# The second gate computed from the attention's products, and its routing placed among the attention's steps

### What is the reference?

```python
def ffn(x, gate_w, expert_w):                      # (512, 8), (8, 512, 512)
    gate_logits = jnp.einsum('bsh,he->bse', x, gate_w)
    top_vals, top_idx = jax.lax.top_k(gate_logits, 2)
    probs = jax.nn.softmax(top_vals, axis=-1)
    w_e = jnp.einsum('bsk,bske->bse', probs, jax.nn.one_hot(top_idx, 8))
    expert_out = jnp.einsum('bsh,eho->bseo', x, expert_w)
    return jnp.einsum('bseo,bse->bso', expert_out, w_e)

def attn(x, Wqk_w, Wqk_b, Wv_w, Wv_b, Wo_w, Wo_b): # HEAD_DIM 64, H 8, E 8
    qk = (x @ Wqk_w.T + Wqk_b).reshape(b, n, H, E, 2)
    q, k = transposed(qk[..., 0]), transposed(qk[..., 1])
    v = transposed((x @ Wv_w.T + Wv_b).reshape(b, n, H, E))
    attn = softmax(einsum('bhqd,bhkd->bhqk', q, k)) / 8.0
    out = einsum('bhsl,bhlv->bhsv', attn, v)       # back to (b, n, 64)
    return out @ Wo_w.T + Wo_b

x = x + 0.5 * ffn(layernorm(x), gate_w, expert_w)
x = x + attn(layernorm(x), ...)
x = x + 0.5 * ffn(layernorm(x), gate_w, expert_w)
```

### What does the change do?

The gate's weights (8 columns) stand beside the projection weights, so that the attention's projections of the normalised tile give `xn2 @ gate` as well. Divided by the attention's reciprocal deviation, that is the gate of the tile before the attention. What the attention adds, `out @ Wo + bo`, gives its part through `gate_o` (Wo and its bias times the gate), in one small product of each tile with `ot`. The sum is `logit_sum`. The second gate has no turned tiles and no products of its own any more. Its routing runs in the steps 3 to 8 of the attention, in pieces by head; only the last quarter's placement follows the attention. Its buffers lie where the low parts of the last three experts' weights were, so these experts are loaded again and their low parts computed again in the second expert stage. The statistics, scales, normalised rows and stores of the second gate also move into the attention's steps.

In the first gate the expert loads are issued by GpSimd and no longer by ScalarE, the weights are turned before the inverse product of the third quarter, and the fillers (products that nobody reads) around the last quarter are 4, 14 and 10 in the place of 12, 12 and 10.

```diff
+LENT = E - 3
+QK = 3 * HD + E
...
@@ SyncE
             gate(1)
+            sp.wait_ge(R[1]["used"], QUARTERS)
+            load_again(0)
+            for b in range(GR):
+                sp.wait_ge(G_store[1][b], 16 * (T // GR))
+            load_again(1)
+            sp.wait_ge(R[1]["wexp"], 1)
+            load_again(2)
             ffn(1)
@@ GpSimd
+            constants_8(0)
             for q in range(QUARTERS):
-                gate_scales(0, q)
+                gate_scales(0, q, QT)
+                load_expert(2 * q)
+                load_expert(2 * q + 1)
...
+                if j == 0:
+                    constants_8(1)
+                if has(j, -1):
+                    gate_scales(1, j - 1, B)
...
-            for q in range(QUARTERS):
-                gate_scales(1, q)
-                if q == 0:
-                    pool.wait_ge(A["pv"], H * BATCH)
-                    constants_8()
             ffn(1)
@@ ScalarE
-                        if k == 0:
-                            for e in LOADS[i]:
-                                load_expert(e)
...
+                    if has(lo, -2) and h in (0, 1):
+                        normalised(1, B * (j - 2) + h)
...
-            gate_1[1](2)
+            for b in range(B):
+                normalised(1, T - B + b)
             ffn(1)
@@ VectorE, expert stage
+                    if k == 1 and LENT <= g + 1 < E:
+                        low_parts(g + 1, s_again[g + 1 - LENT], s_lo_again)
@@ VectorE, step of the attention
+                    if h == 0:
+                        if has(lo, -2):
+                            add_logits(j - 2)
+                        if lo in (4, 6):
+                            place_rank((j - 4) // 2)
+                            place_tiles((j - 4) // 2)
+                        if lo in (5, 7):
+                            collect((j - 5) // 2)
+                        if lo == BATCH:
+                            place_after(2)
+                    if lo in (3, 5, 7):
+                        q = (j - 3) // 2
+                        if h == 1:
+                            choose_top(q)
+                        if h == 2:
+                            choose_index(q)
+                        if h == 3:
+                            choose_mask(q)
+                    if lo in (4, 6):
+                        q = (j - 4) // 2
+                        if h == 1:
+                            place_slots(q)
+                        if h == 3:
+                            place_spot(q)
+                        if h == 5:
+                            place_hot(q)
+                        if h == 6:
+                            place_after(q)
+                    if lo == 7:
+                        if h == 5:
+                            place_rank(2)
+                            place_tiles(2)
+                        if h == 6:
+                            place_slots(2)
+                            place_spot(2)
+                        if h == 7:
+                            place_hot(2)
+                    if lo == BATCH and h == 3:
+                        collect(2)
+                    if lo == BATCH and h == 5:
+                        add_logits(BATCH - 1)
+                        choose_top(3)
+                        choose_index(3)
+                        choose_mask(3)
...
+                        if b == 0:
+                            dve.wait_ge(A["rstd"], f + 1)
+                            nc.vector.reciprocal(dev[:], rstd_a[:, f % 2, :]).then_inc(A["dev"], 1)
+                        dve.wait_ge(A["dev"], f + 1)
+                        nc.vector.tensor_scalar(logit_sum[:, B * f + b, :], bank[b][:, 3 * HD:QK], dev[:, b:b + 1], None,
+                                                ALU.mult).then_inc(A["base"], 1)
...
+                    if tail and h == 7:
+                        dve.wait_ge(A["x2"], B * t + B)
+                        stats(G[1], B * t, B, mv[:, B * t:B * t + B], bstat_1)
...
+            def add_logits(i):
+
+                dve.wait_ge(A["m_out"], i + 1)
+                dve.wait_ge(A["base"], B * i + B)
+                mine = logit_sum[:, B * i:B * i + B, :]
+                nc.vector.tensor_tensor(mine, mine, bank[OF_GATE[i]][:, GATE_AT:GATE_AT + B * E].rearrange("p (b e) -> p b e", e=E),
+                                        ALU.add).then_inc(A["logit"], 1)
...
+            place(3)
+            end()
+            ffn(1, scatter_rows, weights)
@@ TensorE
+            def of_attention(t):
+
+                for b in range(B):
+                    at = GATE_AT + b * E
+                    mm = nc.tensor.matmul(bank[OF_GATE[t]][:, at:at + E], ot[:, b, :], gate_o[:], start=True, stop=True)
+                mm.then_inc(A["m_out"], 1)
...
+                        if lo == BATCH:
+                            of_attention(t)
                         for b in (1, 0):
                             nc.tensor.matmul(bank[(3, 0)[b]][:], ot[:, b, :], wo_b[:], start=True, stop=True).then_inc(A["proj"], 1)
...
                         if lo == BATCH:
-                            gate_1[1](0)
+                            inverse(2)
+                            fill(2, bank[7])
...
-                            mm = nc.tensor.matmul(bank[b][:, 0:3 * HD], xn2t[b][:, c * P:(c + 1) * P], wqkv[:, c, :],
+                            mm = nc.tensor.matmul(bank[b][:, 0:QK], xn2t[b][:, c * P:(c + 1) * P], wqkv[:, c, :],
...
+                    if lo == 7 and h == 4:
+                        prefix(2)
+                    if tail and h == 7 and lo < BATCH:
+                        pe.wait_ge(A["x2"], B * t + B)
+                        if lo in (3, 5):
+                            prefix((j - 3) // 2)
+                        if lo in (4, 6):
+                            inverse((j - 4) // 2)
+                        of_attention(t)
...
-            gate_1[0](2)
-            gate_1[0](3)
-            gate_1[2](2)
+            fill(4, bank[7])
+            prefix(3)
+            fill(14, bank[7])
+            inverse(3)
+            fill(10, bank[7])
             ffn(1)
```

More of the change, by code:

```diff
@@ L149, in build @@
         s_const = sem("s_const")
-        s_nat, s_bo, s_qb, s_gw = sem("s_nat"), sem("s_bo"), sem("s_qb"), sem("s_gw")
+        s_nat, s_qb, s_gw = sem("s_nat"), sem("s_qb"), sem("s_gw")
+        s_again = [sem(f"s_again{e}") for e in range(LENT, E)]
+        s_lo_again = sem("s_lo_again")
         s_gsum, s_gc = sem("s_gsum"), sem("s_gc")
@@ L158, in sems @@
             return [{n: sem(f"{stage_name}{k}_{n}") for n in names} for k in range(2)]
-        G = sems("gate", "bn", "stat", "eps", "rstd", "shift", "neg", "xn", "tr", "xt", "mm", "by_e", "logit")
+        G = sems("gate", "bn", "stat", "eps", "rstd", "shift", "neg", "xn")
+        turn = {n: sem("turn_" + n) for n in ("tr", "xt", "mm", "by_e", "logit")}
         G_store = [[sem(f"store{k}{b}") for b in range(GR)] for k in range(2)]
-        R = sems("route", "step", "mask", "pref", "wexp", "same", "hot", "used", "src", "off")
+        R = sems("route", "step", "mask", "pref", "wexp", "same", "hot", "used", "took", "sum", "src", "off")
         F = sems("ffn", "tr", "hi", "lo", "mm", "y")
@@ L411, in high_part, with normalised @@
                 nc.scalar.copy(w_hi[:, at:at + WH], w_raw[:, at:at + WH]).then_inc(s_w_hi, 1)
[L413 to L418, removed]
+            def normalised(k, t):
+                act.wait_ge(G[k]["neg"], t // (QT, B)[k] + 1)
+                if t >= GR:
+                    act.wait_ge(G_store[k][t % GR], 16 * (t // GR))
+                nc.scalar.activation(stored[k][t % GR], xres[:, t, :], ACT.Identity,
+                                     bias=shifts[:, t:t + 1], scale=rstd[:, t:t + 1]).then_inc(G[k]["xn"], 1)
@@ L419, in turned, with gate @@
+            def gate():
+                for t in range(T):
+                    act.wait_ge(turn["tr"], t + 1)
                     if t >= GR:
[L420 to L424, removed]
+                        act.wait_ge(turn["mm"], t - GR + 1)
+                    nc.scalar.copy(normed_t[t % GR], bank[t % GR][:]).then_inc(turn["xt"], 1)
@@ L454, in gate @@
-                return turned, rest
+                        normalised(0, t - GR)
+                    if t >= T - GR and t % 2 == 0:
+                        high_part(0, t % GR // 2)
+                    if t % GR == GR - 1:
+                        act.wait_ge(turn["mm"], t + 1)
+                        if t >= GR:
+                            act.wait_ge(turn["logit"], t // GR)
+                        nc.scalar.copy(by_expert[:], bank[4][0:E, :]).then_inc(turn["by_e"], 1)
+                for t in range(T - GR, T):
+                    normalised(0, t)
@@ L456, in ffn @@
+                turned_weights()
+                for e in range(1, IN_FFN):
+                    for n in range(2):
+                        high_part(e, n)
             def ffn(k):
@@ L562, in tile, with stats @@
                 return xres[:, t, :]
```

(146 more changed lines are left out.)

305 lines of the change are left out of this document (161 added, 144 removed).

### What did one profiled run look like?

The page is one execution under the profiler, slowest core; times in us unless marked ns, Lnnn a source line. Parts: engine busy times, 40 slices in busy tenths (PEclk is TensorE's granted clock), DMA queues, the critical chain, the costliest instruction groups (busy, mean ns, idle before and its releaser), DMA issues.

```text
span 564.5 us, 9101 instructions
## 1 busy us (share of the span) xinstructions
PE 511.6 (91%) x2816; PEld 372.8 (66%) x2817; DVE 274.2 (49%) x777; ACT 228.2 (40%) x403; POOL 207.8 (37%) x256
## 2 busy tenths in 40 slices
PE   5877799999999988999999999999789999999980
PEld 4556578888888866555556554467558888888860
DVE  2485697223444536466464435635862222435254
ACT  2456465333333344446535543346503333333320
POOL 6210267666666521010001000160035565667530
PEclk9997999999999999999999999999889999999995
DMA  8599145548686510111000000004424555878756
GB/s 255 181 380 402 58 126 174 169 150 269 199 289 193 163 39 0 38 39 37 2 0 1 1 1 1 1 1 150 151 73 137 169 163 163 304 264 294 243 185 223
DMA packets 36258, 80.24 MB, mean 142 GB/s; under 512 B 6428, under 2 KB 6428, under 8 KB 36226
## 3 DMA queue, kind: packets, MB, share of 16 engines
q0 software_dynamic: 12544, 37.34, 21.0%
q1 hardware_dynamic: 18930, 34.09, 17.2%
q10 hardware_dynamic: 4752, 8.41, 4.1%
HBM read 50.45 MB, written 33.03 MB: 148 GB/s over the span
## 4 chain that ended last, share of the span: by engine, by line
PE 83%; DVE 6%; DMA 4%; ACT 3%; issue 2%; ACTq 1%; SPq 0%; POOLq 0%; DVEq 0%
PE bank L1020 13%; PE bank L1021 13%; PE bank L1022 13%; PE bank L1065 11%; PE bank L907 10%; PE bank L936 5%; PE bank L1051 5%; PE bank L1127 4%; PE bank L1080 3%; PE bank L1045 2%; PE bank L913 2%; DMA fbuf<-xn_rows,row_int 1%; DMA fbuf<-y_rows 1%; DMA y_rows<-fbuf,row_int 1%; DMA xres<-in_L_attn_x 1%
## 5 line engine op out<-in xcount | busy, mean ns | idle before, releaser
L1020 PE MATMUL bank<-w_hi,rbuf 128*128 x312 | 130.1, 417 | 0.9 <-DVE rbuf L769 0.8
L329 POOL DMA_INDIRECT fbuf<-xn_rows,row_int x78 | 78.8, 1010 | 126.7 <-DVE row_int L738 65.6
L769 DVE TENSOR_TENSOR rbuf<-bank,rbuf 128x512 fp32r<-128x512 f32 x78 | 53.9, 691 | 144.2 <-ACT rbuf L461 144.2
L1021 PE MATMUL bank<-w_lo,rbuf 128*128 x312 | 123.5, 396 | 0.0
L1022 PE MATMUL bank<-w_hi,rbuf 128*128 x312 | 123.4, 396 | 0.0
L467 ACT COPY fbuf<-bank 128x512 f32<-128x512 f32 x78 | 45.8, 587 | 161.0 <-PE bank L1022 161.0
L335 POOL DMA_INDIRECT y_rows<-fbuf,row_int x78 | 88.7, 1138 | 37.6 <-issue 20.7
L810 DVE TENSOR_REDUCE rmax<-bank 128x2 f32<-128x512 f32 x64 | 42.8, 689 | 68.0 <-PE bank L1051 67.8
L1065 PE MATMUL bank<-fbuf,vaug 128*32 128x256 f32 x256 | 66.8, 384 | 4.4 <-ACT fbuf L518 4.4
L1022 PEld LDWEIGHTS bank<-w_hi,rbuf 128*128 128x128 f32 x312 | 58.7, 188 | 14.2
L1020 PEld LDWEIGHTS bank<-w_hi,rbuf 128*128 128x128 f32 x312 | 58.7, 188 | 12.5 <-issue 1.6
(11 more groups left out here) (146 smaller groups left out, 543.8 us busy)
## 6 DMA issues: line engine op xcount, KB each, us to landing
fbuf<-y_rows SPq DMA_DIRECT2D x44, 256.0 KB, 3.7
xn_rows<-fbuf SPq DMA_DIRECT2D x32, 256.0 KB, 2.7
w_raw<-in_L_ffn_expert_w ACTq DMA_DIRECT2D x8, 1024.0 KB, 12.1
xres<-in_L_attn_x SPq DMA_DIRECT2D x4, 1024.0 KB, 11.4
out<-xres SPq DMA_DIRECT2D x16, 256.0 KB, 4.4
o_t<-y_rows SPq DMA_DIRECT2D x12, 256.0 KB, 5.3
fbuf<-y_rows SPq DMA_DIRECT2D x4, 512.0 KB, 5.5
fbuf<-xn_rows,row_int POOLq DMA_INDIRECT x78, 3.6
```

Of the source, the lines that this page charges most:

```text
L329: nc.gpsimd.indirect_dma_start(out=row[g % U], out_offset=None, in_=xn_rows, in_offset=bass.IndirectOffsetOnAxis(ap=row_int[:, g:g + 1], a ...
L769: nc.vector.tensor_tensor(xt_lo[s], bank[s][:], xt_hi[s].bitcast(F32), ALU.subtract).then_inc(F[k]["lo"], 1)
L1020: nc.tensor.matmul(bank[U + s][:], xt_hi[s][:, cols], w_hi[:, w_cols(off, c)], start=(c == 0), stop=False)
L1021: nc.tensor.matmul(bank[U + s][:], xt_hi[s][:, cols], w_lo[:, w_cols(off, c)], start=False, stop=False)
```

### What were the times without the change?

| | |
|---|---|
| time, median of 3 runs | 568.02 us (564.51 to 570.27) |
| profiled execution, its own time | 566.21 us |
| span of the profile | 564.5 us |
| TensorE matmul busy | 511.6 us (91%) |
| VectorE busy | 274.2 us (49%) |
| ScalarE busy | 228.2 us (40%) |
| GpSimd busy | 207.8 us (37%) |
| share of PE in the chain that ended last | 83% |

### Did it help?

Faster: a run takes 4.0% less time than it did.

| | before | after |
|---|---|---|
| median | 566.96 us (564.51 to 570.27, 4 runs) | 544.73 us (543.90 to 546.07, 4 runs) |
| profiled execution, its own time | 566.21 us | 544.59 us |
| span of the profile | 564.5 us | 542.8 us |

The ratio of after to before is 0.9601, with a 95% interval of 0.9551 to 0.9651: 22 us faster. The experiments ran on two chips, where the kernel before had medians of 566.61 us (565.92 to 576.13, 7 runs) and 567.55 us (563.62 to 573.22, 13 runs). Single runs of one kernel lie up to 3% above its fastest, at a lower granted clock, so the experiments are read by the stages of their profiled executions, and a ratio stands where there is one.

A forecast was written before the change was run, and what follows sets the result against it. The prediction took TensorE to bound the kernel before and after, badly fed between the attention and the second expert stage. Its sum, -31 + 8 + 2.5 - 5.5 = -26 us, gave 542 us, range 532 to 552.

The forecast's parts named there:

- The gap, 31 us saved: From the attention's last projection to the second expert stage's first gather: 10 to 11 us left, 31 us saved.
- The attention, 8 us lost: Inside the attention: small products, prefixes and inverses add 5 us of TensorE, score-loop stalls about 3 us: 8 us lost.
- The second expert stage's entry, 2.5 us lost: Second expert stage: low parts cost VectorE 2 us per expert, their 3 MB meet the first gathers: 2.5 us lost.
- The first gate, 5.5 us saved: Up to its gather at 65.98 us: expert loads leave ScalarE's queue, fewer fillers precede the last prefix: 5.5 us saved.
- The way to the other side: Attention: VectorE delays row maxima, 40 heads lose 0.5 us each; reloads block ten tiles, 15 us: about 572 us; slower 0.03.

### Why was the prediction right in its total and wrong in one term?

The kernel was forecast at 542 us in a range of 532 to 552, faster; it took 544.73 us, 22 us less than before instead of 26. The main cause of the gain is that three of the four quarters of the second gate's routing run inside the attention's steps, where they stand beside TensorE's work, and no longer between the attention and the second expert stage. With the routing put back behind the attention and everything else of the change kept, the profiled execution took 564.06 us against the changed kernel's 544.59, and the kernel could not be told from the one before (ratio 0.997, 0.9915 to 1.0024). The gate's turned tiles and products leaving the gap bring 9.3 us there (34.5 us of gap in that run, 43.8 before), and the attention takes 12 us more for it.

That the total came so near is partly luck. The attention cost 8.8 us more than its term and the second expert stage 1.3 us more; against that the gap and the first gate each gave 2.0 us more than forecast, and the stretches that the sum put at nothing gave 1.8 us.

Term by term:

- **The gap, 31 us saved.** Right in its cause, 2 us short: from the last projection to the gather it fell from 43.8 to 10.8 us, 33 us. One serial quarter of VectorE's short operations stays, as summed; from the end of the projection it took 8.8 us where the sum had 10 to 11.
- **The attention, 8 us lost, of which 5 for TensorE's added products and 3 for stalls.** This is the step that failed, and it failed in the size of the stalls: the attention lost 16.8 us (121.9 to 138.7 between the first and the last projection). TensorE's idle time in it grew from 3.8 to 12.7 us, so 9.0 us of waiting stood where 3 had been put. The other 7.8 us are busy time. The prediction named VectorE's lumps of routing and ScalarE's normalisations as what would stall the score loop. But only 4.7 us of the 16.8 go with the routing, which is what leaving it out of the steps gave back; 12.1 us stay without it, and TensorE's waits for exponentials stay at 8.1 us in six waits. These come from the order in the steps: ScalarE makes one normalisation (0.7 us) ahead of each of the first two exponentials, for which TensorE waits 8.0 us in the changed kernel and 3.8 before, and TensorE's small products stand behind VectorE's last residual addition (2.8 us in two waits). With the normalisations put behind a later exponential TensorE's idle time fell by 5.1 us, with the small products put at the end of the step by 3.1, and with both by 8.1, to 4.7 us: no work was taken out, and the attention took 129.0 us. There, at a granted clock of 1.00, TensorE was busy 124.4 us against 118.1 before, so its added work was 6.2 us where 5 had been put. An ordinary step is then 20.58 us, 0.6 above before; the two small products of a step take about 0.5 of it, the 8 columns more of the projections 0.1.
- **Part of the loss is the clock**, about 1.6 us of busy time in the changed kernel, which the sum did not have. In its step of 25.75 us TensorE waits 1.83 us for the residual addition, behind two pieces of routing of 0.9 us each in VectorE's queue, and then twelve transposes take 2.25 us where they take 1.36 in other steps, and the four products behind them 1.74 where they take 1.00. TensorE's busy time and the granted clock of the changed kernel there:

```profile
314.00:318.00 4.00, 2.54 (x21) 2.54 (x22) 2.80 (x11) 0.59 (x1) 0.89 (x2) 0.87 0.00 0
318.00:322.00 4.00, 3.31 (x17) 1.59 (x15) 0.67 (x2) 2.50 (x5) 0.77 (x4) 0.70 0.00 0
322.00:330.00 8.00, 7.22 (x42) 4.53 (x43) 4.39 (x23) 5.19 (x9) 0.00 (x0) 1.00 0.18 67
```

  A share of 0.70 means that the engine ran part of the stretch at the lower level, 1.2 GHz, and part at 2.4. The Trainium skill, "TensorE: Matmul & The Clock Gate", What's actually happening, says that the throttled state is the default and that activity releases it. This trace agrees: with TensorE busy 3.31 of 4 us and then 7.22 of 8, the share went from 0.70 back to 1.00.
- **The second expert stage's entry, 2.5 us lost.** Right in its cause, 1.3 us short: the stretch from gather to last scatter lost 3.8 us. Two reloads of 1 MB, issued 1.1 us ahead of the first gather, make it land in 7.81 us instead of 3.40, while the DMA engines are 92% busy at 318 GB/s, and TensorE stands 6.8 us instead of 2.2. With the reloads issued behind the first turned tile, that gather landed in 3.50 us and the stretch was 3.3 us shorter. The Trainium skill, "DMA: Bandwidth & Descriptors", Issuing engines are not separate DMA queues, says that DMAs issued by scalar, sync or gpsimd run on the same 16 engines and interleave. This case agrees: reloads issued by SyncE held up a gather issued by GpSimd, by 4.4 us. The low parts took VectorE 2.4 us for each expert, where 2 had been estimated, and cost the kernel nothing that the trace shows: TensorE's only wait in that stage is the one for the first gather.
- **The first gate, 5.5 us saved.** Right in its cause, 2 us short: the first gather came 7.5 us earlier. With the expert loads issued by ScalarE again it came 5.0 us later, and the profiled execution took 5.5 us more. The other 2.5 us belong to what that run kept, the earlier turning of the weights and the fillers: from the inverse product of the third quarter to the gather it took 9.2 us, as in the changed kernel, and 13.4 before. Which of the two it was is not shown.
- **The way to the other side**, that VectorE would delay every row maximum and the reloads block ten tiles, did not come: TensorE has no wait for a row maximum, and waits for the first gather alone.

Left open: an expert tile takes 3.21 us in the changed kernel and 3.24 before, in both expert stages, which over 39 tiles is 1.2 of the 1.8 us that the first one gained. Nothing tried here separates its cause.

### What carries over to other kernels?

A chain of short serial operations is worth moving into a stage where another engine is the limit even if that engine's stage gets longer: 24 us of gap went for 4.7 us of attention. When pieces are put into a pipelined step, look less at the busy share of the receiving engine and more at what each piece stands ahead of in its in-order queue, and give it a place where the engine idles until its next task: the same normalisations, moved there, took 5.1 us of TensorE's idle time away. Compare such moves by the bounding engine's idle time and its granted clock, and not by the time alone: the times of the two moves and of both together (2.6 us less, 7.3 more, 9.7 less in the attention) looked as if the moves needed each other, while the idle time saved simply added (5.1, 3.1, 8.1 us). Large loads that are not needed at once belong behind the first small transfer of a stage; here that shortened the stage by 3.3 us, and no gain in the total was shown.

### What did the runs show that was not expected?

- A wait of the same length can leave the clock alone or not. With the small products at the end of the step, TensorE stood 1.12 us at the same place in two steps, one after the other: after the first wait the granted clock stayed at 1.00, and after the second it was 0.57 for 8 us, so that this step took 24.3 us and the first 21.6. Over the attention the clock was 0.91, and the same instructions kept TensorE busy 136.4 us instead of 125.9. This, and not more waiting, made the profiled execution 8 us slower than the changed kernel's (552.48 us against 544.59). What decides between the two is not shown, nor whether the place of the products has a part in it.
- The first gather after a stage of computing is a poor place for bulk transfers: 7.81 us beside 2 MB of reloads, 3.50 us without.
